# One-hot tiles of a graph network's gather, written as 5, 3 or 7 rows a small gap apart

## What was changed

A one-hot tile held C x 128 elements in one run. Now it is held as 5, 3, 7 or 3 rows (for the four layers' C of 5, 6, 7, 6) with two unused elements behind each row: rows of 128, 256, 128 and 256 elements at a pitch of 130, 258, 130 and 258. The source of the comparison still lies in one run and is only viewed in the same rows. The matmuls read the same 128 columns at their new places.

```diff
+        def hot_shape(l):
+            odd = C[l] if C[l] % 2 else C[l] // 2
+            return odd, C[l] * P // odd + 2
+
+        def hot_column(l, s, a, c):
+            per = C[l] // hot_shape(l)[0]
+            return hot(l, s)[:, a, c // per, c % per * P:(c % per + 1) * P]
+
         def hot(l, s):
-            n = NT * C[l] * P // 2
+            odd, pitch = hot_shape(l)
+            n = NT * odd * pitch // 2
...
-            return space[0:NP, o:o + n].bitcast(BF16).rearrange("p (a e) -> p a e", a=NT)
+            return space[0:NP, o:o + n].bitcast(BF16).rearrange("p (a c e) -> p a c e", a=NT, c=odd)
...
-                                        ps[:, BANK0[l][q] + c - c0, 0:NB * D], hot(l, s)[:, a, c * P:(c + 1) * P],
+                                        ps[:, BANK0[l][q] + c - c0, 0:NB * D], hot_column(l, s, a, c),
...
             def hot_tile(l, s, a):
-                return v.tensor_scalar(hot(l, s)[:, a, :], srow16(l, s), nid5[:, a:a + 1], None, ALU.is_equal)
+                odd, pitch = hot_shape(l)
+                return v.tensor_scalar(hot(l, s)[:, a, :, 0:pitch - 2], srow16(l, s).rearrange("n (c e) -> n c e", c=odd),
+                                       nid5[:, a:a + 1], None, ALU.is_equal)
```

## The program it belongs to

```
h_edge = ((atom[src] + bond) @ W).reshape(-1, H, D)       # layer 0: attention, sum by dst
msg = h[:, k, :][src] * g[:, k:k + 1]                     # layer 1: four Gaussian kernels, sum by dst
s = segment_max(f[src] * norm[src] * norm[dst], dst)      # layer 2: maximum by dst
out = segment_sum(alpha[:, None] * h[src], dst)           # layer 3: attention, sum by dst
x = layernorm(x + layer(x))                               # after each
```

## Where the time went without the edit

| | |
|---|---|
| median of 3 runs | 3483.17 us (3478.58 to 3483.76) |
| profiled execution, its own time | 3480.24 us |
| span of its profile | 3478.4 us |
| TensorE matmul busy | 2659.6 us, 76% |
| VectorE busy | 2427.9 us, 70% |
| GpSimd busy | 2385.1 us, 69% |
| ScalarE busy | 1370.3 us, 39% |
| mean granted TensorE clock | 0.883 |

### Profiler output for the unedited kernel

How to read it: one execution, slowest core, us unless ns; L and a number is a source line. 1 busy time by engine, 2 the same in 40 slices (tenths; PEclk the granted TensorE clock), 3 DMA queues, 4 the chain that set the end, 5 groups by cost and what they waited for, 6 DMA issues and landing times.

```text
span 3478.4 us, 68494 instructions
## 1 busy us (share of the span) xinstructions
PE 2659.6 (76%) x18026; PEld 1908.9 (55%) x18026; DVE 2427.9 (70%) x8072; ACT 1370.3 (39%) x5560; POOL 2385.1 (69%) x2346
## 2 busy tenths in 40 slices
PE   2499888888449877888856999999961788888873
PEld 1277666666436555555554666666651555655553
DVE  6488777777668788888853565656554587777786
ACT  1266656666417778788830000000000133333332
POOL 6777777777437777777635566666646777777763
PEclk9899988998669998899957999999985899999995
DMA  7145444444214555555541222222221233332321
GB/s 216 33 127 160 138 139 139 139 138 130 92 35 154 190 177 173 173 177 192 173 146 43 68 71 80 71 80 71 80 67 22 61 80 76 82 82 73 82 75 40
DMA packets 170505, 378.00 MB, mean 109 GB/s; under 512 B 79079, under 2 KB 101895, under 8 KB 158558
## 3 DMA queue, kind: packets, MB, share of 16 engines
q1 hardware_dynamic: 86222, 287.58, 22.4%
q0 software_dynamic: 83984, 87.77, 13.8%
HBM read 155.39 MB, written 219.59 MB: 108 GB/s over the span
## 4 chain that ended last, share of the span: by engine, by line
DVE 26%; issue 22%; POOL 18%; PE 14%; DMA 13%; DVEq 3%; SPq 2%; ACT 1%; POOLq 0%; ACTq 0%
POOL ring_big L525 14%; PE ps L789 13%; DMA xw<-quot_tab 9%; DVE rows_big L1228 5%; DVE rows_big L1204 5%; DVE ring_big L1086 3%; POOL rows_big L562 3%; DVE rows_big L1322 3%; DVE wz L1064 2%; DVEq L81 2%; DMA rows_big<-dst_rows,bound_i 1%; DVE ring_big L1085 1%; POOL er_edges L536 1%; DMA run_tab<-rows_big 1%; SPq L384 1%
## 5 line engine op out<-in xcount | busy, mean ns | idle before, releaser
L525 POOL DMA_INDIRECT ring_big<-x_tab,idx x1575 | 1543.3, 980 | 640.0 <-issue 465.2
L789 PE MATMUL ps<-gauss,wz 125*128 125x320 bf16 x7020 | 1002.3, 306 | 229.5 <-DVE wz L1064 199.1
L789 PEld LDWEIGHTS ps<-gauss,wz 125*128 125x128 bf16 x7020 | 696.4, 100 | 534.8 <-DVE ring_big L1086 168.5
L525 POOL DMA_INDIRECT ring_big<-in_x,idx x585 | 611.9, 1046 | 181.4 <-issue 177.1
L789 PE MATMUL ps<-spare_big,wz 125*128 125x320 bf16 x3375 | 521.3, 321 | 116.8 <-DVE wz L1064 112.4
L789 PE MATMUL ps<-er_mx,wz 125*128 125x320 bf16 x3240 | 481.9, 314 | 156.1 <-DVE wz L1064 151.8
L1204 DVE SCALAR_TENSOR_TENSOR rows_big<-rows_big,wexp 128x65 f32<-128x65 f32 x2088 | 521.0, 278 | 84.0 <-DVEq L1195 75.2
L1086 DVE COPY_PREDICATED ring_big<-mask,ps 128x192 f32<-128x192 uint8 (+2 forms) x1440 | 522.2, 363 | 12.2 <-DVE rows_big L1204 2.2
L650 ACT ACTIVATE rows_big<-ring_big,gauss 128x64 f32<-128x64 f32 x1944 | 467.8, 333 | 156.5 <-DVE ring_big L1086 91.6
L630 ACT ACTIVATE rows_big<-ring_big,wexp 128x64 f32<-128x64 f32 x2106 | 515.2, 337 | 0.1
L789 PEld LDWEIGHTS ps<-spare_big,wz 125*128 125x128 bf16 x3375 | 351.4, 105 | 277.3 <-issue 87.6
(11 more groups left out here) (263 smaller groups left out, 2015.0 us busy)
## 6 DMA issues: line engine op xcount, KB each, us to landing
run_tab<-rows_big SPq DMA_DIRECT2D x36, 2304.0 KB, 9.0
run_tab<-rows_big SPq DMA_DIRECT2D x36, 1188.0 KB
run_tab<-rows_big SPq DMA_DIRECT2D x45, 594.0 KB, 3.4
rows_big<-in_edge_attr SPq DMA_DIRECT2D x45, 576.0 KB, 4.2
run_tab<-rows_big SPq DMA_DIRECT2D x45, 576.0 KB, 3.1
ring_big<-x_tab,idx POOLq DMA_INDIRECT x1575
run_tab<-spare_big SPq DMA_DIRECT2D x9, 2304.0 KB
xw<-quot_tab SPq DMA_DIRECT2D x90, 187.5 KB
```

What stands on the lines that cost most here:

```text
L525: nc.gpsimd.indirect_dma_start(ring[:, s, j, 0:D], None, x_tab[l], bass.IndirectOffsetOnAxis(ap=idx[:, s, j:j + 1], axis=0)).then_inc(gath ...
L789: last = nc.tensor.matmul(ps[:, BANK0[l][q] + c - c0, 0:NB * D], hot(l, s)[:, a, c * P:(c + 1) * P], split(l)[:, t, a * NB:(a + 1) * NB, : ...
```

## On the chip

Slower: a run takes 3.4% more time than it did.

| | before | after |
|---|---|---|
| median | 3483.47 us (4 runs, 3478.58 to 3483.82) | 3601.61 us (4 runs, 3596.66 to 3606.8) |
| ratio | 1 | 1.0343 (95%: 1.0325 to 1.0361) |
| VectorE busy | 2427.9 us | 2581.4 us |
| GpSimd busy | 2385.1 us | 2332.8 us |
| mean granted TensorE clock | 0.883 | 0.873 |

The account below looks back on a forecast made before the run. GpSimd's gathers were taken to bound the first layer and nearly the second and fourth, TensorE to be closer to the limit in the third. 3483 - 60 + 30 = 3453 us; predicted 3455 us, 8 times in 10 between 3405 and 3505 us.

Parts of the forecast that it names:

- The write stops holding up GpSimd: Gathers beside one-hot writes: an odd-row tile can't be halved, so gathers fall from 1.08 us to 0.95 us.
- the price: In GpSimd's gathers beside one-hot writes: 0.13 us claimed for each of five gathers a group.
- The tile's stream runs at half its pace: VectorE's one-hot write: 0.2 us of a tile's 0.43 us is stream, so each tile takes 0.2 us longer.
- 60 us gained, as three layers are paced by gathers: GpSimd's gathers: 29 us a layer, 88 us in three layers, of which 60 us was credited.
- Only 30 us of VectorE's added 180 us on the path, the rest falls into its waits: VectorE's 900 tiles: 180 us added, mostly inside waits for gathers; 30 us counted, chiefly in the second and third layers.
- The strongest way to the other side, 3520 us: Three layers: slower tiles stretch VectorE's groups by 1 us, GpSimd's gain becomes waiting; 3520 us; slower had chance 0.25.

Follow-up runs that it names:

- wide writes: Kernel before, plus one VectorE write of 288 fp32 zeros ahead of each of a group's five one-hot tiles in the last three layers: 3590.62 us, ratio 1.0335.
- run 420: Not a follow-up run: the words say that a 768-element tile written as one contiguous stretch took 420 ns, against 424 ns in six rows.

## Looking back

### Why the prediction was wrong

The main cause: written in an odd number of rows from a source in one run, a one-hot tile takes VectorE 0.60 us in place of 0.41 us (768 elements). About 620 such tiles stand in the loops of the last three layers, so 0.19 us each is 118 us, and these loops lost 121.5 us: all of it lay on the path where the forecast had let most of it fall into waits. The kernel took 3601.6 us against 3483.5 us. Added writes that lengthened the steps by about the same 0.19 us, in the last three layers and beside tiles that stayed in one run, gave 3590.6 us. Tiles with gaps but at full pace, in six rows in the second and fourth layers, gave 3480.7 us.

Point by point:

- *The write stops holding up GpSimd.* Right: a gather beside a tile went from 1.08 us back to 0.94 us. The row of 0.95 us that the prediction took for a gather with VectorE quiet was misread: a multiplication of 1.35 us, one of whose inputs lies in PSUM, ran on VectorE from 1210.76 us. The 52 gathers of the second layer's loop with nothing on VectorE took 0.95 us too, so the price stands. The shorter gather agrees with the Trainium skill, "SBUF — State Buffer", section "Who interferes with whom", by which a VectorE write in a two-port mode and GpSimd exclude each other.
- *The tile's stream runs at half its pace.* Right: 0.2 us were forecast and 0.19 us measured (the medians over all tiles outside the spare buffers are 605 and 414 ns). Undisturbed tiles of 640 and 896 elements took 0.37 and 0.44 us before, 0.54 and 0.67 us after; the slopes are 0.27 and 0.51 ns an element, so the stream runs at half the pace. The trace agrees with the Trainium skill, "Vector Engine (DVE) Microarchitecture Reference", section 5.1, which gives four results a cycle to such a write that can be split over two ports and two to one that can't. With six rows, an even number, the tile took 424 ns in the mean.
- *60 us gained, as three layers are paced by gathers.* Wrong. Busy time did fall by 53 us, but only the first layer is paced by gathers, and it gained 13.6 us; with the change in that layer alone the kernel took 3470.6 us, 8.6 us less than before. I had read the second and fourth layers as near that limit from 12 gathers at 1.3 us, 15.6 us a group. The fourth layer's groups took 647.8 / 44 = 14.7 us, less than that: the ring holds five groups, some of which are gathered ahead of the loop. In the loop itself GpSimd issued 501 gathers, which with the 0.30 us behind each come to 635 of its 647.8 us, and 507 gathers or 667 of 714.1 us in the second layer. So it was near the limit in the fourth, but in both it was done early, and VectorE's own chain came last. With the shorter gathers GpSimd only waited more (gaps of over 0.5 us: none in these two loops before, 71 and 35 us after). The chain of waits was read in the first layer alone and its answer carried over to the others.
- *Only 30 us of VectorE's added 180 us on the path, the rest falls into its waits.* This is the step that failed most. VectorE's added busy time was 154 us. The last three loops lost 121.5 us, and 14 us more went outside the loops. VectorE's idle time was no slack: in the loops of the second, third and fourth layers it was 121.1, 277.7 and 136.7 us before and 126.8, 282.1 and 139.3 us after. In the second layer nearly half of it (57 us) is a pause behind the branch at the end of each turn of VectorE's own loop, which waits for nobody. VectorE's waits there for matmuls that its own fifth tile had released fall in groups where these ran slowly (17 of the 42 groups that write tiles before, 28 after), and such a wait moves along with the tile; in the other groups VectorE itself came last. In the third and fourth layers it waits for a load of tile sources that is issued when its own group has ended and the group's rows go out to memory. With that load issued ahead of the store of those rows, the change cost 67.5 us in place of 118, and the fourth layer gained 7.1 us.
- *The strongest way to the other side, 3520 us,* named the right direction: slower tiles stretch VectorE's groups by 1 us in three layers and GpSimd's gain turns into waiting. But 1 us times 45 groups times three layers is 135 us. With the 14 us that the first layer turned out to gain, its own price would have been 3483 + 135 - 14 = 3604 us.

TensorE's clock is a small part of it. In the second layer the granted clock fell from 0.92 to 0.89 (1060 to 1700 us), both between the two levels of 1.2 and 2.4 GHz, while TensorE stood idle longer ahead of its fifth tile. The first halves of a group, 45 matmuls, took 6.28 us where the clock was full and 7.7 us or more in 17 of 42 groups before and in 28 after. But VectorE's idle time in that loop grew by only 5.7 of the 44.8 us that the loop lost, and its waits for TensorE by 9 us (32.8 to 41.8 us), so the clock can hardly be worth more than that there. In the third and fourth layers' loops VectorE's idle time grew by 4.4 and 2.6 us.

What stays open: how much of the third layer's remaining 26 us, with the earlier load, goes through TensorE and how much through the load. The late place for wide writes wasn't tried, so what the cycle through TensorE is worth in the second layer rests on the traces, not on a run that moves the work. Why VectorE pauses at the end of a turn of its loop isn't shown by any run.

### What to carry to other kernels

Before you call an engine's idle time slack, ask what ends it. If that was started by the same engine, the wait is part of a cycle: it moves along with the work and absorbs nothing. If nothing ends it, as with the pauses at the end of a loop's turn, it is a fixed cost and absorbs nothing either. Afterwards compare the idle time of each stage before and after. Read the chain of waits once for each stage; that gathers set the pace in the first layer said nothing of the three others. Freeing an engine pays only where that engine ends last: here the same edit was worth -13.6 us in one layer and +45 us in the next, and with one load issued earlier, the fourth layer changed sides.

### What the runs showed of the hardware

- Gaps between the rows of a VectorE write cost nothing. Six rows at a pitch of 130 took 424 ns for 768 elements in the mean, one run 420 ns.
- With source and tile both in the same odd number of rows the write was fast again, but not fully. 3 rows of 256 took 0.48 us, 5 rows of 128 0.41 us and 7 rows of 128 0.48 us, against 0.41, 0.37 and 0.44 us in one run. If the write lasts as long as twice the larger half of its rows (2 of 3, 3 of 5, 4 of 7) at the 0.27 ns an element of one run, 256, 128 and 128 elements more, the additions are 0.07, 0.03 and 0.03 us, which is what was measured within 0.01 us. The Trainium skill, "Vector Engine (DVE) Microarchitecture Reference", section 5.1, says that the first port takes the larger half of an odd outermost count.
- A VectorE write that waits for nothing and is followed by another can hide most of its length: in the second layer 128 zeros, 165 ns busy, added 0.01 us to the median of a pair of steps and 0.03 us to the mean, since the tile behind it then took 0.30 us and not 0.41. In the fourth layer the same write added 0.13 us to the mean (1.12 against 0.99). Busy times of single instructions don't add up to a period.
- A small DMA can be the link of a cycle. In the third layer the source load was issued 5.1 us (median) before VectorE could go on; in 7 pieces a partition it was 6.4 us.
- At the end of a turn of its loop VectorE stood idle behind the branch with no semaphore to wait for: 5.0 to 7.8 us in the second layer, 2.9 to 3.2 us in the third and 2.7 to 3.0 us in the fourth, once every five groups, in the kernel before.
